# A macaron block with causal linear attention: chunks of 128 tokens, batched states, shared PSUM banks and a new order of statements

### What does this kernel compute?

```python
def ffn(x):                       # integer weights / 127, hidden size 768
    return (silu(x @ wg.T) * (x @ wu.T)) @ wd.T

def attention(x):
    q, k, v = split(x @ qkv_w + qkv_b)          # 16 heads of 16
    q, k = elu(q) + 1, elu(k) + 1
    context = q · cumsum_over_tokens(k ⊗ v)
    norm    = q · cumsum_over_tokens(k)
    return (context / (norm + 1e-6)) @ out_w + out_b

x = x + 0.5 * ffn(layernorm(x))
x = x + attention(layernorm(x))
x = x + 0.5 * ffn(layernorm(x))
```

### What was edited?

Attention now takes a chunk of 128 tokens as one block: the state products of all chunks of a half are done together into one bank, masked by one VectorE instruction and summed by GpSimd. The scores of one chunk fill four banks; VectorE masks two of them, ScalarE copies the other two and GpSimd masks them. PSUM banks are given out by tables that all uses share, so that gate, up and down products of neighbouring steps have different banks. The program of each engine is a list of single statements of several stages. The first rstd is a Newton iteration on VectorE, and VectorE makes the constants. The check of limits sums flags by a matmul and is done in the first FFN. Gate and up weights are loaded and converted in thirds. The input is loaded straight into the tile that the residual is added to. The ELU is made of `x+1`, a minimum and an Exp.

```diff
-SUB = P // 2
+THIRD = F // 3
-GATE, UP = 0, 1
-DOWN = 2
-SC = 4
-NUM = 6
-STATE = 7
+GATE_BANK = (2, 4, 6, 0, 4, 7, 4, 6, 1, 5, 1, 2, 5, 0, 5, 6, 3, 6, 7, 0, 4, 7, 0, 4)
+UP_BANK = (3, 5, 7, 1, 6, 1, 5, 0, 4, 2, 4, 0, 7, 2, 0, 7, 5, 3, 5, 6, 3, 5, 6, 3)
-WARM = (13, 3, 4, 4, 5, 4)
+WARM = (34, 6)
...
 # GpSimd
-            nc.gpsimd.affine_select(out=ident[:, :], in_=ident[:, :], compare_op=ALU.not_equal, fill=1.0,
-                                    base=0, pattern=[[-1, P]], channel_multiplier=1)
...
+            def mask_high(b, n):
+                pool.wait_ge(high_copied, b * N_CH + (n + 1))
+                own = half_scores(n, 2)
+                nc.gpsimd.tensor_tensor(own, own, causal[:, :].unsqueeze(1).unsqueeze(1).broadcast_to([P, 2, 4, P]),
+                                        ALU.mult).then_inc(high_masked, 1)
+            def add_states(b, h):
+                pool.wait_ge(ku_masked, b * 2 + (h + 1))
+                for m in range(1 + 3 * h, 4 + 3 * h):
+                    if m > 1:
+                        pool.wait_ge(state_done, b * N_ADD + m - 1)
+                    nc.gpsimd.tensor_tensor(state[:, m], state[:, m], state[:, m - 1], ALU.add).then_inc(state_done, 1)
-            def largest_of_all():
-                pool.wait_ge(limits_ready, 1)
-                nc.gpsimd.partition_all_reduce(absmax_all[:, :], absmax[:, :], P,
...
 # ScalarE
+                    gate16(0)
+                    up16(0)
+                    gate16(1)
+                apply_pair(b)
+                    gate16(2)
+                copy_xt(split, b, 1, 0)
+                copy_xt(split, b, 1, 1)
...
+            def copy_high(b, n):
+                act.wait_ge(s_done, b * N_CH + (n + 1))
+                if n > 1:
+                    act.wait_ge(pv_done, b * N_CH + (n - 1))
+                nc.scalar.activation(half_scores(n, 2), pair_of_banks(SC_BANK[n], 2), ACT.Copy).then_inc(high_copied, 1)
...
 # VectorE
+            def newton_rstd(b, at):
...
+                for i in range(3):
+                    now = guess[:, i % 2]
+                    done(nc.vector.scalar_tensor_tensor(out=square[:, :], in0=now, scalar=-0.5, in1=now,
+                                                        op0=ALU.mult, op1=ALU.mult))
+                    done(nc.vector.tensor_tensor(product_v[:, :], square[:, :], var_eps[:, :], ALU.mult))
...
+            def mask_low(b, n):
...
+                nc.vector.tensor_tensor(half_scores(n, 0), pair_of_banks(SC_BANK[n], 0),
+                                        causal[:, :].unsqueeze(1).unsqueeze(1).broadcast_to([P, 2, 4, P]),
+                                        ALU.mult).then_inc(low_masked, 1)
...
 # TensorE
+            def score(b, n):
...
+                for f in range(KE):
+                    for g in range(4):
+                        rows = slice(QUAD * g, QUAD * g + QUAD)
+                        last = nc.tensor.matmul(ps[:, SC_BANK[n][g], f * PAIR:f * PAIR + PAIR],
+                                                kT[rows, h, f, tok], qz[rows, h, f, :, tok],
+                                                start=True, stop=True)
...
+            def count_flags():
+                pe.wait_ge(flags_ready, 1)
+                nc.tensor.matmul(ps[0:1, CHECK_BANK, 0:2 * NL], ones[:, 0:1], flags[:, :],
+                                 start=True, stop=True).then_inc(flags_counted, 1)
```

More of the change, by code:

```diff
@@ L35 @@
 PAIR = 2 * P
-SUB = P // 2
-GROUP = 32
+QUAD = 32
 KE = E // P
 KF = F // P
+THIRD = F // 3
 LN_EPS = 1e-5
@@ L334, in attention_in @@
[L334 to L343, removed]
@@ L345, in lo_of_h @@
-            def lo_of_h(split, b, steps):
-                if split:
[L347 to L352, removed]
+                pool.wait_ge(biases_loaded, 16 * 3)
+                pool.wait_ge(xn_ready, b * N_XN + 2 * (3 + h) - 1)
@@ L529, in program @@
-                gate(split, b, range(18, 2 * NS))
+                hi_of_h(split, b, 13)
+                silu_of(b, 14)
+                hi_of_h(split, b, 14)
+                silu_of(b, 15)
+                silu_of(b, 16)
+                hi_of_h(split, b, 15)
+                hi_of_h(split, b, 16)
+                copy_xt(split, b, 6, 0)
+                silu_of(b, 17)
+                copy_xt(split, b, 6, 1)
+                hi_of_h(split, b, 17)
+                silu_of(b, 18)
+                hi_of_h(split, b, 18)
@@ L578, in ln_apply @@
+            def ln_apply(b, at, i):
+                h = (at - 1) % 2
+                dve.wait_ge(rstd_ready, b * N_LN + at)
                 if at > 1:
-                    dve.wait_ge(xt_done, 2 * (at - 1))
-                for t in range(T):
-                    last = nc.vector.tensor_scalar(xn[:, t, :], src[:, t, :], mean[:, t:t + 1],
+                    dve.wait_ge(xt_done, b * 2 * N_LN + 2 * (at - 2) + i + 1)
+                for t in (2 * i, 2 * i + 1):
+                    last = nc.vector.tensor_scalar(xn[:, t, :], xr[:, h, t, :], mean[:, t:t + 1],
@@ L898, in program @@
-                step(22, 23)
-                last_lo_of_h(split, b, 2 * NS - 1)
+                    largest_out()
+                lo_of_h(split, b, 5)
                 if split:
                     compare_with_limits()
-                residual(split, b, 1, 1)
+                gate_times_up(split, b, 6)
+                residual(split, b, 0, 0)
+                residual(split, b, 0, 1)
+                if split:
+                    decide()
+                ln_stats(b, 3)
+                gate_times_up(split, b, 7)
@@ new lines, in program @@
+                q_or_k(b, 0, 2)
+                scan(b, 0, 0)
+                min_of(b, 0, 3)
+                v_bank(split, b, 0, 0)
+                q_or_k(b, 0, 3)
+                residual(split, b, 1, 0)
+                scan(b, 0, 1)
+                residual(split, b, 1, 1)
+                mask_low(b, 0)
+                ln_stats(b, 4)
+                v_bank(split, b, 0, 1)
+                mask_low(b, 1)
+                ln_apply(b, 4, 0)
+                mask_states(b, 0)
+                ln_apply(b, 4, 1)
@@ new lines, in program @@
+                lo_of_xt(split, b, 6, 0)
+                lo_of_xt(split, b, 6, 1)
+                gate_times_up(split, b, 17)
+                lo_of_h(split, b, 17)
+                gate_times_up(split, b, 18)
+                residual(split, b, 2, 0)
+                residual(split, b, 2, 1)
+                gate_times_up(split, b, 19)
+                gate_times_up(split, b, 20)
+                gate_times_up(split, b, 21)
+                gate_times_up(split, b, 22)
+                lo_of_h(split, b, 22)
@@ L904, in _ @@
+                gate_times_up(split, b, 23)
+                lo_of_h(split, b, 23)
+                residual(split, b, 3, 0)
+                residual(split, b, 3, 1)
             program(True, 0)
@@ new lines, in ffn_terms, with gate @@
+            def ffn_terms(split, h, w, w16, m):
+                part, col = divmod(m * P, THIRD)
+                cols = slice(col, col + P)
+                if split:
+                    return [(w16[:, part, k, cols], xT16[:, h, k, r, :]) for k in range(KE) for r in (HI, LO)]
+                return [(w[:, part, k, cols], xT[:, h, k, :]) for k in range(KE)]
+            def gate(split, b, n):
+                h, m = divmod(n % NS, KF)
+                if m == 0:
+                    xt_read(split, b, 2 * (2, 4, 10, 12)[n // KF] // 2)
+                if split and n < KF and n % 2 == 0:
+                    pe.wait_ge(wg16_ready, n // 2 + 1)
+                product(ps[:, GATE_BANK[n], :], ffn_terms(split, h, wg, wg16, m)).then_inc(gate_done, 1)
@@ new lines, in up, with down @@
+            def up(split, b, n):
+                h, m = divmod(n % NS, KF)
+                if split and n < KF and n % 2 == 0:
+                    pe.wait_ge(wu16_ready[n // 2], 1)
+                product(ps[:, UP_BANK[n], :], ffn_terms(split, h, wu, wu16, m)).then_inc(up_done, 1)
+            def down(split, b, n):
+                x, k = divmod(n, KF)
+                if split and n == 0:
+                    pe.wait_ge(wd16_ready, 1)
+                pe.wait_ge(h_lo_done if split else h_done, b * N_GU + (n + 1 + 2))
@@ L1030, in score @@
-            def score(b, n, i):
-                if i == 0 and n % T == 0:
-                    pe.wait_ge(qz_done, b * 8 + (4 * (n // T) + 4))
-                if i == 0 and n > 0:
-                    pe.wait_ge(masked, b * N_CH + n)
-                if i == 1:
-                    pe.wait_ge(s_done, b * 2 * N_CH + (2 * n + 1))
-                for f in range(KE):
-                    for g in (2 * i, 2 * i + 1):
-                        rows = slice(GROUP * g, GROUP * g + GROUP)
-                        col = i * KE * P + f * P
-                        for a in range(2):
-                            at = n % T * P + a * SUB
-                            last = nc.tensor.matmul(ps[a * SUB:a * SUB + SUB, SC + g % 2, col:col + P],
```

(137 more changed lines are left out.)

1462 lines of the change are left out of this document (812 added, 650 removed).

### What did one profiled run look like?

One profiled execution on the slowest core, in us unless ns is written; L12 is line 12 of the kernel. 1 busy time (PEld: TensorE's weight loads), 2 busy tenths in 40 slices (PEclk: granted clock), 3 DMA queues, 4 the chain that ended last, 5 costly groups with the idle time before them and its releaser, 6 DMA issues.

```text
span 191.6 us, 4388 instructions; the slowest of 8 cores (179.0 to 191.6 us)
## 1 busy us (share of the span) xinstructions
PE 157.5 (82%) x1897; PEld 90.2 (47%) x1897; DVE 118.8 (62%) x242; ACT 67.1 (35%) x113; POOL 58.1 (30%) x64
## 2 busy tenths in 40 slices
PE   7300699699789999899799997999999999999800
PEld 2100434446243655577474653655567556355500
DVE  2303748985872496569974799944572588783230
ACT  3030234364347695500024952312123233444200
POOL 2007105335444229411312267003033060244000
PEclk9955579889999999999999888655788888888855
DMA  5998100000000000000000000000000000300003
GB/s 133 269 286 242 56 0 2 3 0 0 0 0 3 2 0 3 0 3 7 5 0 3 0 2 3 3 0 3 3 3 3 0 0 0 109 0 3 0 28 94
DMA packets 4504, 6.11 MB, mean 32 GB/s; under 512 B 384, under 2 KB 3712, under 8 KB 4480
## 3 DMA queue, kind: packets, MB, share of 16 engines
q1 hardware_dynamic: 4480, 5.77, 10.3%
HBM read 4.72 MB, written 1.05 MB: 30 GB/s over the span
## 4 chain that ended last, share of the span: by engine, by line
PE 45%; DVE 25%; issue 15%; ACT 8%; POOL 4%; POOLq 0%; DVEq 0%; ACTq 0%
PE ps L915 22%; PE ps L982 6%; DVE xn L582 6%; PE ps L1095 4%; PE ps L1047 3%; PE ps L929 3%; DVE stats L558 3%; PE ps L1069 2%; DVE scores L664 2%; DVE h L604 2%; DVE xr L623 2%; DVE kcum L657 2%; ACT elu_e L461 2%; DVE rden L683 2%; PE ps L1077 2%
## 5 line engine op out<-in xcount | busy, mean ns | idle before, releaser
L351 POOL TENSOR_TENSOR hT<-h,hT 128x512 f16<-128x512 f32 x22 | 26.2, 1194 | 54.8 <-ACT hT L440 54.8
L915 PE MATMUL ps<-xT,wg 128*128 128x512 f16 x96 | 30.1, 444 | 0.6 <-ACT silu L435 0.3
L915 PE MATMUL ps<-xT,wu 128*128 128x512 f16 x96 | 28.1, 420 | 1.3 <-DVE h L604 1.3
L440 ACT ACTIVATE hT<-h 128x512 f16<-128x512 f32 x24 | 15.1, 630 | 38.6 <-DVE h L604 38.6
L982 PE MATMUL ps<-wd,hT 128*128 128x256 f16 x192 | 27.7, 295 | 0.3 <-DVE hT L616 0.2
L604 DVE SCALAR_TENSOR_TENSOR h<-ps,silu 128x512 f32<-128x512 f32 x24 | 16.5, 689 | 16.6 <-ACT silu L435 8.6
L982 PEld LDWEIGHTS ps<-wd,hT 128*128 128x128 f16 x192 | 19.6, 105 | 8.0 <-issue 2.7
L929 PE MATMUL ps<-ident,xn 128*128 128x128 f32 x48 | 8.5, 318 | 17.4 <-DVE xn L582 17.2
L435 ACT ACTIVATE silu<-ps 128x512 f32<-128x512 f32 x24 | 14.2, 590 | 15.7 <-PE ps L915 15.6
L915 PEld LDWEIGHTS ps<-xT,wu 128*128 128x128 f16 x96 | 9.3, 106 | 16.3 <-issue 7.6
L915 PEld LDWEIGHTS ps<-xT,wg 128*128 128x128 f16 x96 | 9.6, 107 | 13.4 <-issue 6.3
(11 more groups left out here) (96 smaller groups left out, 220.8 us busy)
## 6 DMA issues: line engine op xcount, KB each, us to landing
xin<-x SPq DMA_DIRECT2D x4, 256.0 KB, 8.3
out<-xr SPq DMA_DIRECT2D x4, 256.0 KB, 2.5
wg<-w_gate SPq DMA_DIRECT2D x1, 768.0 KB, 8.1
wu<-w_up SPq DMA_DIRECT2D x1, 768.0 KB, 10.5
wd<-w_down SPq DMA_DIRECT2D x1, 768.0 KB, 13.0
wqkv<-w_qkv SPq DMA_DIRECT2D x1, 768.0 KB, 11.5
wo<-w_out SPq DMA_DIRECT2D x1, 256.0 KB, 11.4
bv<-b_v SPq DMA_DIRECT2D x1, 128.0 KB, 7.0
```

Source lines behind the costliest of these rows:

```text
L351: nc.gpsimd.tensor_tensor(hT16[:, s // KF, s % KF, 1, :], h32[:, n % 2, :], hT16[:, s // KF, s % KF, 0, :], ALU.subtract).then_inc(h_lo_do ...
L440: nc.scalar.activation(hT16[:, s // KF, s % KF, 0, :], h32[:, n % 2, :], ACT.Copy).then_inc(h_hi_done, 1)
L915: last = nc.tensor.matmul(dst, stationary, moving, start=(i == 0), stop=(i == len(terms) - 1))
```

### What were the times without the change?

| | before |
|---|---|
| median of the runs | 190.04 us |
| the profiled execution, span of its slowest core | 191.6 us |
| cores of the profiled execution | 179.0 to 191.6 us, granted clock 0.937 to 0.825 |
| busy: TensorE, VectorE, ScalarE, GpSimd | 157.5, 118.8, 67.1, 58.1 us |
| granted clock, 62 to 90 us | 1.00 |
| granted clock, 120 to 150 us | 0.67, TensorE busy 30.00 of 30.00 us |
| granted clock, 150 to 192 us | 0.75 |
| first gate product starts | 23.91 us |
| gate weights: issued, landing | 1.80 us, 8.1 us later |
| up weights: issued, landing | 2.30 us, 10.5 us later |
| last down product starts | 180.34 us (its weight loads) |

### What was predicted before the run?

It took GpSimd, then weights, to bound the start, TensorE products and VectorE with latencies the middle, and the check of limits the end: 190 - 9 - 6 - 8 - 4 + 1 = 164 us, range 152 to 176.

### What happened to the run time?

The kernel now needs 14.8% less time.

The change makes the kernel faster: 161.44 us, the median of four runs (160.47 to 163.42), against 189.14 us for four runs of the kernel before. The ratio is 0.852, with a 95% interval of 0.843 to 0.861, so some 28 us. The profiled execution has a span of 158.2 us on its slowest core.

The account below looks back on a forecast made before the run.

Parts of the forecast that it names:

- minus 9: Start: first rstd in small VectorE steps and constants on VectorE bring the first gate product to about 14 us from 23.9.
- minus 6: End: moving the check of limits to the middle, with a one-column matmul, removes 5.82 us of GpSimd issue: 6 us less.
- minus 8 over four chunks: Second-half attention: a chunk of 128 with fewer, wider products takes 3 us of TensorE instead of 5.0: 8 us less.
- 4 more: First half, bound by VectorE and latencies: overlapping projections, LayerNorm and chunks saves 4 us more.
- give back 1 us: Allowance of 1 us against the gain, for doubled masked area and less clock granted to denser TensorE work.
- The high masks: Attention: masking the other half by ScalarE copy and GpSimd product adds about 19 us on GpSimd, mostly hidden.
- the rival path: GpSimd's start-up wait moves to its first arithmetic; masks put GpSimd on each chunk's path, 8 x 3 us: 193 us; slower 0.03.

### Why the sum came out right although three of its causes were wrong

The prediction was 164 us; 161.4 was measured. Its terms were off on both sides and cancelled in part, so that the number came this near is in part luck.

The main cause of the outcome is the reduction across partitions on GpSimd, which the change takes out of the program. With that alone taken out of the old kernel (a product of one column counts flags instead, in the same place) the time fell from 189.0 to 175.7 us. The new kernel with its constants made on GpSimd as before took 160.0 us; with the reduction put back as well it took 169.2 us. In programs that hold both it and GpSimd's selections (`affine_select`, which makes the identity and the masks), GpSimd does nothing from 1.9 to 15.4 us (2.4 to 15.9 us in the new kernel), shown only as issue, time in which the engine waited for nothing that the profile shows. The Trainium skill, "GPSIMD Engine Reference", section 2.1 Instruction dispatch, says that the first call to a freshly loaded kernel pays about 6 us with no instruction visible in the profile; the waits ahead of the reduction at the end, 5.82 and 6.01 us, agree. The 13.5 us at the start is longer. It falls into the time in which the weights are loaded, but what it waits for there was not measured.

**The start, "minus 9".** The step said that the first normalisation was held by GpSimd, and that a Newton iteration and constants on VectorE in place of GpSimd's would free it: first gate product at 14 us in place of 23.9. That is 9.9 us by its own numbers, not 9. The first gate product did come 8.1 us earlier, at 15.83 us. But the step named the wrong cause: with constants and rstd back on GpSimd, and no reduction in the program, the selection ran at 2.6 us, the gate product came at 14.77 us and the kernel took 160.0 us. I read an idle stretch in front of the selection as the selection's own price. The row said "issue", that is, nothing that the profile shows, and the same word stood ahead of the reduction at the end; those two belonged together. The step also missed two things that gave time back. The constants on VectorE took it until 7.16 us, of which 3.21 us went to three additions of 32x32 elements, while GpSimd cleared a large tile. With the constants back on GpSimd and the reduction in the program, a VectorE cast that began during that clear took 3.68 us, and the next cast of the same size 0.42 us. The Trainium skill, "SBUF — State Buffer", section "Who interferes with whom", has VectorE and GpSimd share a pair of ports, which one of them can hold for a whole instruction; both overlaps in time agree, but no run moved the clear alone. And ScalarE stood 4.12 us before the attention weights while gates were due, so that TensorE idled 4.13 us and was then granted half speed for a while (0.50 from 28 to 32 us on the slowest core).

**The end, "minus 6".** The step took the whole 5.82 us of issue as time on the path. In the old trace's fastest core the last down product ended at 168.3 us and the residual that waited for the check began at 172.2, so 3.9 us were lost. The step's own size was too large by 2 us. With the check alone put back at the end of the new kernel the time was 162.8 us, 1.6 above it, and the trace shows the residual held by only 0.2 to 0.7 us, as VectorE makes the last two low parts there and GpSimd is free early.

**The larger products, "minus 8 over four chunks".** The step took 5.0 us of TensorE for two blocks of 64 tokens and 3 us for one chunk of 128 with larger products. It failed outright. With every score, past and value product cut in two the new kernel took 161.1 us, the same as without. The durations it was built on, 0.85 and 1.06 us, came from a stretch of half speed on a slow core; at full clock the value products of a block took 0.45 us and its scores 0.59. So two blocks cost 2.8 us and not 5.0, and the chunk that replaced them costs 2.7. The table of the profile before even has the 0.67 for that stretch. On the fast cores the second half's attention, from its first mask to its last normalisation, took 22.4 us before and 21.7 after.

**The overlap, "4 more".** The step expected 4 us from overlapping projections, LayerNorm and chunks. The mechanism was right and the size was half of what it is. With only the overlap between the first half's last chunks and the second half's projections undone, the kernel took 169.2 us: 8.0 us for this one place. VectorE was idle there for 5.7 of 18 us, against 0.1 with the overlap. Some of the 8.0 us may be clock, as all eight cores then stood at half speed for 3 to 7 us in the second half's attention, and four of eight for about 3 us with the overlap.

**The clock, part of "give back 1 us".** The step feared less clock for denser work. The sign was wrong: in the profiled executions it was granted more, 0.963 to 0.991 after, 0.825 to 0.937 before. Six products of zeros at a place where the old kernel's TensorE idled brought it from 188.4 to 185.0 us, and the half-speed stretch of five cores was on none.

**The high masks.** That GpSimd's 19 us more for half of the masking would be mostly hidden held: its masks took 19.8 us, 2474 ns each, it waited 40.7 us elsewhere for ScalarE, and it has 1% of the chain that ended last. So the rival path, with GpSimd on the path of each chunk, did not come about. Its 193 us was not worked out either: 8 x 3 us on top of 164 gives 188.

The parts measured alone do not add up to a ledger. The reduction is worth 13.3 us in the old kernel and 9.1 in the new one (with constants on GpSimd), the overlap 8.0 in the new, and the zeros 3.4 in the old. The traces give a better one. Each has a core whose clock was 1.00 through attention, 179.0 us long before and 154.7 after. Of the 24.3 us between them, 7.1 lie ahead of the first gate product, 12.0 from there to the first mask of the second half, 0.8 from there to its last normalisation, and 4.4 behind that. The 12.0 us hold the overlap, worth 8.0 by its own run. What is left belongs to parts that were not tested alone: the separate banks for neighbouring gates and ups, the batched states, and the earlier maxima of the weights. The slowest cores gained more than 24.3 us (191.6 to 158.2), as they got clock back besides.

### What carries over to other kernels?

When GpSimd idles as "issue" before its first real instruction, look at what else its program holds, not at that instruction alone: in two kernels here one rare operation at the far end cost the start, and a TensorE product with a column of ones can replace it. Before a duration is used as a price, read the granted clock of the window it stands in, and take it from a core at full clock. When independent halves of a computation each leave VectorE waiting for ScalarE, running the tail of one inside the head of the other was worth more here than making the products larger.

### What did the runs show of the hardware that was not expected?

- GpSimd's first selection waited 11.8 to 14.0 us on all 24 cores of three traces where the program also held a reduction across partitions (the old kernel, the same with more zeros, and the new one with GpSimd's constants and the reduction). It waited 0.24 us on all 16 cores of two traces without the reduction.
- The power on GpSimd, in a program with the reduction but without selections, showed no such wait: 1.06 us, at 21.7 us of the run. GpSimd had nothing to do for 14.5 us before it, so a wait there could have been hidden.
- Two cores of one die were at 1.00 while the other two were at 0.81 and 0.50 in the same microseconds; the slow cores were also those whose span was longest (190.4 and 191.6 against 181.9 and 179.0 us).
- A VectorE cast of 128x512 elements (int32 to fp16) took 3.68 us when it began just behind the start of a GpSimd clear of 3.55 us, 1.03 us when it began 0.75 us before such a clear ended (the kernel with GpSimd's constants and no reduction), and 0.42 us with no clear beside it.
- Halving the width and doubling the number of small fp32 products raised their busy time by 22% (scores, 9.2 to 11.2 us) and 9% (values, 8.6 to 9.4 us).
